# One queue instead of two for the late row copies: SyncE copies the rows of all three late heads, with 32 addresses a load

## What was changed

ScalarE copies no rows any more, and its eight pieces are gone from its loop. SyncE copies the rows of heads 1, 4 and 7, each after the same two waits as before. One load brings 32 addresses into registers in place of 16, so a head has 4 loads in place of 8. The gathers of GpSimd and all arithmetic stay.

```diff
-SP_HEADS = (1, 7)
-ACT_HEADS = (4,)
-LATE_HEADS = sorted(SP_HEADS + ACT_HEADS)
-ACT_PIECES = 8
+LATE_HEADS = (1, 4, 7)
+SP_ROWS = P
 LATE = TOPK - 1
-LATE_LOAD = 16
+SP_LOAD = 32
...
         def fetch_rows(eng, h, first, count):
 
-            for p0 in range(first, first + count, LATE_LOAD):
-                _, at = nc.values_load_multi_w_load_instructions(
-                    late_index[:, LATE_HEADS.index(h), p0:p0 + LATE_LOAD], engines=[eng.engine],
-                    min_val=0, max_val=(HEADS * NUM_KV - 1) * ROW_BYTES,
...
-                for i in range(LATE_LOAD):
-                    p = p0 + i
-                    eng.dma_start(rows[p:p + 1, h % RING, LATE, :].bitcast(mybir.dt.uint8),
-                                  table_bytes[bass.ds(at[i], ROW_BYTES)].unsqueeze(0)).then_inc(late_rows_in[h], 16)
+            _, at = nc.values_load_multi_w_load_instructions(
+                late_index[:, LATE_HEADS.index(h), first:first + count], engines=[eng.engine],
+                min_val=0, max_val=(HEADS * NUM_KV - 1) * ROW_BYTES,
...
+            for i in range(count):
+                p = first + i
+                eng.dma_start(rows[p:p + 1, h % RING, LATE, :].bitcast(mybir.dt.uint8),
+                              table_bytes[bass.ds(at[i], ROW_BYTES)].unsqueeze(0)).then_inc(late_rows_in[h], 16)
...
             def fetch_late_rows(t, h):
-                if h not in SP_HEADS:
+                if h not in LATE_HEADS:
                     return
                 sp.wait_ge(late_index_ready, late_count(t, h))
                 sp.sem_inc(sp_gate, 1)
                 sp.wait_ge(combined, t * HEADS + h + 1)
                 sp.sem_inc(sp_gate, 1)
-                fetch_rows(sp, h, 0, P)
+                for first in range(0, SP_ROWS, SP_LOAD):
+                    fetch_rows(sp, h, first, min(SP_LOAD, SP_ROWS - first))
...
-            def fetch_late_piece(b, c, piece):
-
-                for lead, pieces in ((3, (0, 1, 2)), (2, (3, 4, 5)), (1, (6, 7))):
-                    t, h = b * TILES + (c + lead) // HEADS, (c + lead) % HEADS
-                    if h in ACT_HEADS and piece < len(pieces):
-                        if pieces[piece] == 0:
-                            act.wait_ge(late_index_ready, late_count(t, h))
-                            act.sem_inc(act_gate, 1)
-                        fetch_rows(act, h, pieces[piece] * LATE_LOAD, LATE_LOAD)
...
-                        fetch_late_piece(b, c, 0)
...
-                        fetch_late_piece(b, c, 1)
...
-                        fetch_late_piece(b, c, 2)
```

More of the change, by code:

```diff
@@ L229, in build @@
         dve_own = sem("dve_own")
-        dve_gate, pool_gate, sp_gate, act_gate = (sem(n) for n in ("dve_gate", "pool_gate", "sp_gate", "act_gate"))
+        dve_gate, pool_gate, sp_gate = sem("dve_gate"), sem("pool_gate"), sem("sp_gate")
         table_bytes = table.rearrange("a b -> (a b)").bitcast(mybir.dt.uint8)
@@ L234, in fetch_rows @@
         def fetch_rows(eng, h, first, count):
-            for p0 in range(first, first + count, LATE_LOAD):
-                _, at = nc.values_load_multi_w_load_instructions(
-                    late_index[:, LATE_HEADS.index(h), p0:p0 + LATE_LOAD], engines=[eng.engine],
-                    min_val=0, max_val=(HEADS * NUM_KV - 1) * ROW_BYTES,
-                    skip_runtime_bounds_check_because="an index is h * NUM_KV plus two positions below NUM_KEYS")
-                for i in range(LATE_LOAD):
-                    p = p0 + i
-                    eng.dma_start(rows[p:p + 1, h % RING, LATE, :].bitcast(mybir.dt.uint8),
-                                  table_bytes[bass.ds(at[i], ROW_BYTES)].unsqueeze(0)).then_inc(late_rows_in[h], 16)
+            _, at = nc.values_load_multi_w_load_instructions(
+                late_index[:, LATE_HEADS.index(h), first:first + count], engines=[eng.engine],
+                min_val=0, max_val=(HEADS * NUM_KV - 1) * ROW_BYTES,
+                skip_runtime_bounds_check_because="an index is h * NUM_KV plus two positions below NUM_KEYS")
+            for i in range(count):
+                p = first + i
+                eng.dma_start(rows[p:p + 1, h % RING, LATE, :].bitcast(mybir.dt.uint8),
+                              table_bytes[bass.ds(at[i], ROW_BYTES)].unsqueeze(0)).then_inc(late_rows_in[h], 16)
         block = ctx.enter_context(nc.Block())
```

## The computation

```python
kv_scores, indices = _pk(x, Wq_pk, pk_keys)          # 16 of each, per token and head
ind = indices + offsets[None, None, :, None]         # offsets = head * NUM_KV
k = jnp.einsum('bnhk,bnhkd->bnhd', kv_scores, keys_table[ind])
v = jnp.einsum('bnhk,bnhkd->bnhd', kv_scores, values_table[ind])
sim = jnp.einsum('bihd,bjhd->bhij', q, k)            # causal, softmax, then the sum over v, then Wo
```

## Where the time went without the edit

| | |
|---|---|
| time, median of 3 runs | 10339.32 us (10338.86 to 10366.91) |
| the profiled execution: its time, its span | 10365.22 us, 10363.4 us |
| GpSimd busy (POOL) | 7590.9 us, 73% |
| VectorE busy (DVE) | 6515.1 us, 63% |
| TensorE busy (PE) | 5224.1 us, 50% |
| ScalarE busy (ACT) | 2954.6 us, 29% |
| DMA engines, the gathers' queue | 35.6% of 16 engines' span |
| DMA engines, SyncE's and ScalarE's queues | 1.2% and 0.4% |
| granted TensorE clock, mean | 0.716 |

### Its profile

How to read it: one execution, slowest core, us unless ns; L and a number is a source line. 1 busy time by engine, 2 the same in 40 slices (tenths; PEclk the granted TensorE clock), 3 DMA queues, 4 the chain that set the end, 5 groups by cost and what they waited for, 6 DMA issues and landing times.

```text
span 10363.4 us, 145303 instructions
## 1 busy us (share of the span) xinstructions
PE 5224.1 (50%) x18333; PEld 3795.6 (37%) x18333; DVE 6515.1 (63%) x31469; ACT 2954.6 (29%) x9670; POOL 7590.9 (73%) x8009
## 2 busy tenths in 40 slices
PE   6554555545445445454454554545544544545545
PEld 3333333334333333333333333333333333333333
DVE  5656666566666566566665665656656656656566
ACT  3222223223222232222222322322222222223222
POOL 2777777777777777777777777777777777777775
PEclk8677777767767677676776777767777776767767
DMA  2333333333333333333333333333333333333333
GB/s 61 108 109 109 109 109 109 109 109 108 109 109 106 109 108 107 108 106 108 107 108 108 107 108 108 108 107 107 107 107 109 107 107 108 106 108 108 108 108 85
DMA packets 462923, 1100.60 MB, mean 106 GB/s; under 512 B 155184, under 2 KB 204976, under 8 KB 461744
## 3 DMA queue, kind: packets, MB, share of 16 engines
q0 software_dynamic: 384000, 1049.09, 35.6%
q1 hardware_dynamic: 61328, 32.00, 1.2%
q10 hardware_dynamic: 16544, 9.47, 0.4%
HBM read 1085.74 MB, written 4.19 MB: 105 GB/s over the span
## 4 chain that ended last, share of the span: by engine, by line
SPq 53%; issue 18%; ACTq 16%; PE 6%; ACT 5%; DMA 1%; DVE 1%; DVEq 0%
SPq L243 41%; ACTq L243 15%; SPq L237 12%; ACT diags L428 2%; DMA big<-table 1%; PE bank L625 1%; ACTq L237 1%; PE bank L615 1%; PE bank L656 1%; PE bank L671 1%; PE bank L670 1%; ACT probs L479 1%; ACT probs_t L492 1%; PE bank L652 1%; PE bank L588 1%
## 5 line engine op out<-in xcount | busy, mean ns | idle before, releaser
L337 POOL DMA_INDIRECT big<-table,row_index x8000 | 7589.6, 949 | 2713.1 <-issue 2576.5
L615 PE MATMUL bank<-big,diags 128*128 128x256 f32 x8192 | 2668.0, 478 | 1995.5 <-DMA big<-table 1876.3
L615 PEld LDWEIGHTS bank<-big,diags 128*128 128x128 f32 x8192 | 1949.3, 251 | 2529.1 <-issue 2205.2
L943 DVE TENSOR_TENSOR bank<-bank,causal 128x128 f32<-128x128 f32 x512 | 153.1, 299 | 2827.4 <-PE bank L625 2826.0
L428 ACT ACTIVATE diags<-ident,weight 128x128 f32<-128x128 f32 x4104 | 1349.3, 390 | 815.3 <-issue 815.3
L868 DVE SCALAR_TENSOR_TENSOR bank<-big,weight,bank 128x256 f32<-128x256 f32 x3072 | 1505.0, 490 | 107.8
L640 PE MATMUL bank<-ident,probs 128*128 128x128 f32 x1280 | 292.3, 333 | 1325.0 <-DVE probs L938 1325.0
L670 PE MATMUL bank<-ident,k_now 128*128 128x128 f32 x512 | 207.0, 404 | 1343.1 <-ACT v_store L500 1343.0
L499 ACT ACTIVATE k_now<-bank,weight_rsum 128x128 f32<-128x128 f32 x512 | 182.9, 357 | 2286.6 <-PE bank L652 1640.3
L492 ACT ACTIVATE probs_t<-bank 128x512 f32<-128x512 f32 (+3 forms) x512 | 224.0, 438 | 2109.5 <-PE bank L640 1235.1
L640 PEld LDWEIGHTS bank<-ident,probs 128*128 128x128 f32 x1280 | 157.1, 158 | 1536.6 <-DVE probs L938 1535.7
(11 more groups left out here) (124 smaller groups left out, 8065.7 us busy)
## 6 DMA issues: line engine op xcount, KB each, us to landing
big<-table SPq DMA_DIRECT2D x16384, 1.0 KB
big<-table ACTq DMA_DIRECT2D x8192, 1.0 KB
big<-table,row_index POOLq DMA_INDIRECT x8000, 2.8
x_in<-x SPq DMA_DIRECT2D x67, 64.0 KB
v_store<-x SPq DMA_DIRECT2D x16, 256.0 KB, 2.8
out<-result SPq DMA_DIRECT2D x64, 64.0 KB
k_store<-adj SPq DMA_DIRECT2D x1, 1024.0 KB, 11.1
diags<-wqpk_t ACTq DMA_DIRECT2D x1, 512.0 KB, 7.6
```

The costliest lines, as they stand in the source:

```text
L337: pool.indirect_dma_start(out=rows[:, h % RING, k, :], out_offset=None, in_=table, in_offset=bass.IndirectOffsetOnAxis(ap=row_index[:, h, ...
L615: mm(ps_kv[:, 0:2 * P], diags[:, c % 2, k, :], rows[:, (c % HEADS) % RING, DVE_ROWS + k, :], start=(k == 0), stop=False)
```

## Forecast, written ahead of the run

Before, GpSimd's gathers and a nearly equal loop of SyncE's copies plus units with ScalarE's issuing bound a tile; afterwards GpSimd alone. 10339 - 100 = 10239 us, so 10240 us was predicted, range 10195 to 10400.

## On the chip

Faster: a run takes 1.2% less time than it did.

The changed kernel takes 10220.37 us (median of 4 runs, 10219.3 to 10221.09) against 10339.09 before: a ratio of 0.9882, 95% interval [0.987, 0.9894]. The profiled execution took 10219.92 us, its span is 10218.1. Executions of one kernel differ here by up to 28 us (10338.66 to 10366.91 before), so the experiments are compared by their ratio to the kernel before in runs on the same chip.

A forecast was written before the change was run, and what follows sets the result against it.

The forecast's parts named there:

- The load's price: SyncE's register loads: two thirds of a load's time estimated fixed, so a tile with three heads takes 160 - 10 = 150 us.
- The forecast's slower side: Load time grows with its addresses, SyncE needs 160 us plus hand-overs a tile and bounds: about 10440 us; slower 0.17.
- At most 136.6 us are to be had: GpSimd's idle time spent waiting for others, 2713.1 - 2576.5 us, taken as the most the change could save.
- count of about 100 us: Saving counted on for the whole kernel, out of at most 136.6 us of GpSimd's waits for others.
- 1.27 us a gather: GpSimd's time per gather: 8000 gathers with 7589.6 us of work and 2576.5 us in fixed gaps.
- the 156 to 157 us: GpSimd's share of a tile, said to lie above SyncE's estimated 150 us, so that GpSimd alone bounds.

## Review

### Why the prediction was right, and which of its terms were off

**The main cause.** Before, a tile's loop ran through SyncE copying heads 7 and 1 back to back (104 to 107 us) and then through units lengthened by ScalarE's issuing of head 4's rows; it took 158.9 us, a little more than GpSimd's 125 gathers need. The change took the loop under GpSimd's time, and the kernel now runs at GpSimd's rate, 156.6 us a tile: GpSimd's idle time that something other than the fixed gap of about 0.30 us ahead of each gather ended fell from 136.6 to 2.5 us, the chain that ended last turned from 53% SyncE and 16% ScalarE's issuing into 73% gathers and 24% gaps, and the time fell to 0.9882 of before (10339.09 to 10220.37 us). That much the prediction said, with 10240 us, and it held. In ScalarE's part it was the time of issuing that counted: TensorE waited for single rows 128 times before, and each time for SyncE's. SyncE's rows of two heads before, in two tiles, with the store between them (start us, length us):

```profile
5058.22 106.94 SPq L243 DMA_DIRECT2D big<-table  x256
5165.40 0.39 SPq L280 DMA_DIRECT2D out<-result  x1
...
5219.51 104.40 SPq L243 DMA_DIRECT2D big<-table  x256
```

**Which half of the change did it.** The prediction told it as one story: ScalarE is relieved, and the wide load is what lets SyncE take the third head. The runs split it. With the wide load (32 addresses) alone, ScalarE still copying head 4, the kernel took 0.9887 of before; without any copies of head 4 and with the narrow load (16 addresses) it took 0.9888. Each of the two shortens one part of the same loop by at least the some 2 us a tile that separated it from GpSimd, so each alone brings the whole gain, and together they bring no more. Moving head 4 to SyncE without the wide load made the kernel slower, 1.0139 of before. So the move was not needed for the gain, and it spends room: it costs SyncE its 49 us of waiting a tile, which the wide load alone leaves untouched (3166.7 us in all).

**The load's price was mis-sized.** The prediction put two thirds of a load's time down as fixed, so that twelve loads fewer would save 10 us a tile and SyncE would need 150. No row of the kernel before shows such a split, as all loads there are of 16 addresses. Measured, a load of 16 takes 1.232 us and one of 32 takes 2.123, so by these two little more than a quarter of a narrow load is fixed (2 x 1.232 - 2.123 = 0.341 us): 24 x 1.232 - 12 x 2.123 = 4.1 us saved in the loads, 5.0 us with what surrounds them. SyncE needs 155.7 us a tile. The forecast's slower side, SyncE as the bound at about 160 us a tile, is what the narrow load with three heads gave (160.9 us, (10490.7 - 194) / 64). The wide load escaped it with some 0.7 us to spare under GpSimd's 156.4, not 6. That the spare is small shows when one gather a tile is left out of the changed kernel: GpSimd would give back 80 us, some 40 came (0.9843 of before), and the chain moved to SyncE (79%). GpSimd hardly waited there either (5.5 us), and its gathers took 950 ns in place of 947, some 24 us over the kernel, so how much of the missing 40 us is SyncE's is not shown.

On spreading DMA issue, the Trainium skill ("Perfetto Trace Analysis", section DMA Optimizations) says that balancing over the engines that can issue may help where the making of descriptors, and not the transfer, is the bottleneck. The runs agree where SyncE's issuing bounds: with all three heads on SyncE and loads of 16 the kernel took 1.0139 of the one that shared the rows with ScalarE. With loads of 32, where GpSimd bounds, sharing brought nothing: 0.9882 of before with all three heads on SyncE, 0.9887 with head 4 on ScalarE.

**"At most 136.6 us are to be had" came near by two errors that nearly cancel.** GpSimd's waits before (us in all, times, longest):

```profile
POOL big L337 <- issue: 2576.5, 7836, 182.9
POOL big L337 <- DVE row_index L842: 90.6, 135, 2.6
POOL big L337 <- PE bank L652: 46.0, 29, 2.8
```

The 136.6 us of waits for others contain the fixed gap of about 0.30 us that every gather has anyway, 135 + 29 = 164 times or 49 us; the idle time ahead of the gathers fell by only 90.8 us. The prediction left out the end of the kernel: behind its last gather the kernel before still ran 58.8 us, for a last head on SyncE, and now 20.2, which gives 38.6. The rest of the difference of 145.3 us between the two profiled executions, 15.9 us, is gathers of 947 in place of 949 ns on the mean. Nothing here shows the cause of these 2 ns, and they can't be put down to the change: the kernel with the wide load alone also has 947, the one without head 4's copies 949, at 0.9887 and 0.9888 of before. The prediction gives no working for its count of about 100 us; that it lay near the 118.7 measured is luck.

**The time of a gather was misread.** The prediction's 1.27 us a gather counts as a gap the 182.9 us that GpSimd waits before its first gather. By 1.27 us, 125 gathers would take 158.8 us, the whole tile of before, and nothing could be gained. A gather of 0.949 us and its gap of 0.305 make 1.254 us, 125 of them 156.8; the 156 to 157 us by which the prediction went on is right, but does not follow from its 1.27.

### What to carry to other kernels

Where two engines' loops are within a few per cent of each other, the second sets what any cure of the first can bring: compute its time per tile first, and then take the smallest edit that gets under it. Here a wider load on SyncE alone was enough, and moving work onto the same queue was not needed. Before an engine that waits 49 us a tile is given work, add up its new time from end to end, loads and loop included. Take the mean over the whole loop: SyncE's loop holds two tiles, and in the changed kernel the shorter of them took 154.4 us where the mean is 155.7.

### What the runs showed of the hardware

A register load of SyncE from `late_index` costs mostly by its addresses: medians of 1.232 us for 16 and 2.123 us for 32, so (2.123 - 1.232) / 16 = 0.056 us an address and, by the straight line through both, about 0.34 us fixed. The Trainium skill ("DMA: Bandwidth & Descriptors", section Latency and other measured facts) gives a floor of about 600 ns to such a load and says that the compiler unrolls four times by default to spread it. That there is a fixed part worth spreading agrees with the runs. No run here has a load of few addresses, so none shows the floor itself; the straight line would put the fixed part below it.

TensorE's matmuls of the weighted sum grew from 478 to 543 ns on the mean, while its granted clock in the profiled executions went from 0.716 to 0.704 of full speed and its idle time ahead of them from 1995.5 to 4331.9 us:

```profile
L615 PE MATMUL bank<-big,diags 128*128 128x256 f32 x8192 | 2668.0, 478 | 1995.5 <-DMA big<-table 1876.3
...
L600 PE MATMUL bank<-big,diags 128*128 128x256 f32 x8192 | 3096.1, 543 | 4331.9 <-DMA big<-table,row_index 4160.6
```

It cost little: TensorE was waiting for gathers, and makes up 2% of the chain that ended last.
